# Moving a ScalarE copy behind the next turn's first gate eviction in an LSTM kernel

### Which function is being tuned?

```python
h = relu(einsum('ts,bsh->bth', adj, x @ Wg0 + bg0))
h = relu(einsum('ts,bsh->bth', adj, h @ Wg1 + bg1))
for p in range(1, MAX_SKIP + 1):
    nw = Tv // p
    wins = h[:, :nw * p, :].reshape(Bv * nw, p, Hd)
    last = _lstm_last(Wih[p-1], Whh[p-1], bih[p-1], bhh[p-1], wins)
    h = h.at[:, jnp.arange(nw) * p + (p - 1), :].set(last.reshape(Bv, nw, Hd))
# one LSTM step: i, f, g, o = split(x_t @ Wih.T + h @ Whh.T + bias)
#   c = sigmoid(f) * c + sigmoid(i) * tanh(g);  h = sigmoid(o) * tanh(c)
```

### What was edited?

`even_tokens(g)` is called in the next slot's `lstm_turn`, directly behind its first gate eviction, and no longer after turn g's tanh and the split pieces of slot g. The copy itself and its waits are the same, and only ACT's list changes. As the turn behind a p = 1 turn always exists, all 16 copies are still made.

```diff
@@ -614,6 +614,15 @@
                 act.wait_ge(agg_mm, n + 1)
                 nc.scalar.activation(agg[i][0][:, :], ps[:, :], ACT.Copy).then_inc(agg_hi, 1)
 
+            def even_tokens(g):
+
+                r, chain, p, step, sub, nb = TURNS[g]
+                act.wait_ge(h_done, g + 1)
+                if r > 0:
+                    act.wait_ge(turn_mm, batch_of(r - 1, chain, sub) + 1)
+                nc.scalar.activation(h32[:, chain, 0::2, sub], cell[:, tile_of(g), 0:T // 2], ACT.Copy)\
+                    .then_inc(even_done, 1)
+
             def lstm_turn(g):
 
                 r, chain, p, step, sub, nb = TURNS[g]
@@ -635,6 +644,9 @@
                                          ACT.Tanh if gt == G_GATE else ACT.Sigmoid,
                                          bias=gate_bias[:, 4 * (p - 1) + gt:4 * (p - 1) + gt + 1])\
                         .then_inc(gates_act, 1)
+
+                    if j == 0 and g > 0 and TURNS[g - 1][2] == 1:
+                        even_tokens(g - 1)
                 if p >= 3 and step + 1 < p:
                     act.wait_ge(h_done, STATES_AT[r, chain, p])
                     act.wait_ge(even_done, EVEN_AT[r, chain])
@@ -644,20 +656,9 @@
                 nc.scalar.activation(gate[:, tile_of(g), G_GATE, 0:size], cell[:, tile_of(g), 0:size], ACT.Tanh)\
                     .then_inc(tanh_ready, 1)
 
-            def even_tokens(g):
-
-                r, chain, p, step, sub, nb = TURNS[g]
-                act.wait_ge(h_done, g + 1)
-                if r > 0:
-                    act.wait_ge(turn_mm, batch_of(r - 1, chain, sub) + 1)
-                nc.scalar.activation(h32[:, chain, 0::2, sub], cell[:, tile_of(g), 0:T // 2], ACT.Copy)\
-                    .then_inc(even_done, 1)
-
             for slot in range(N_SLOTS):
                 lstm_turn(slot)
                 for splits in (True, False):
-                    if not splits and TURNS[slot][2] == 1:
-                        even_tokens(slot)
                     for kind, n in PRE_AFTER[slot]:
                         if (kind in SPLITS) == splits:
                             if splits:
```

### What did one profiled run look like?

The page is one execution under the profiler, slowest core; times in us unless marked ns, Lnnn a source line. Parts: engine busy times, 40 slices in busy tenths (PEclk is TensorE's granted clock), DMA queues, the critical chain, the costliest instruction groups (busy, mean ns, idle before and its releaser), DMA issues.

```text
span 572.9 us, 8138 instructions
## 1 busy us (share of the span) xinstructions
PE 514.4 (90%) x2761; PEld 439.0 (77%) x2761; DVE 423.3 (74%) x974; ACT 355.6 (62%) x679; POOL 194.6 (34%) x299
## 2 busy tenths in 40 slices
PE   3998999698989999999999999999869998895866
PEld 3787778597988788989987889899657898773546
DVE  3656666787876888778568887775686888877867
ACT  2544755464568666667586666676766777446864
POOL 5402003413310457137003562350033515146941
PEclk9999899798999999999999999999999999998997
DMA  8300020000001110202021101010730000500007
GB/s 233 100 19 2 0 93 18 2 18 1 20 18 38 55 38 37 76 1 74 1 93 54 40 37 57 1 55 1 292 131 18 19 2 20 189 32 0 1 2 293
DMA packets 17838, 31.22 MB, mean 54 GB/s; under 512 B 1498, under 2 KB 6020, under 8 KB 17796
## 3 DMA queue, kind: packets, MB, share of 16 engines
q1 hardware_dynamic: 16804, 30.17, 15.5%
q10 hardware_dynamic: 992, 0.52, 0.3%
HBM read 19.16 MB, written 11.53 MB: 54 GB/s over the span
## 4 chain that ended last, share of the span: by engine, by line
PE 48%; issue 21%; DVE 11%; POOL 9%; ACT 6%; POOLq 3%; DMA 1%; DVEq 0%; ACTq 0%
PE gate_ps L1086 10%; PE gate_ps L1087 9%; PE gate_ps L1088 9%; PE pre_ps L1087 4%; PE pre_ps L1088 4%; PE pre_ps L1086 4%; POOL x_pre L368 3%; PE post_ps L1086 3%; POOL z_back L423 3%; PE post_ps L1088 2%; PE post_ps L1087 2%; POOLq L366 2%; ACT gate L644 2%; ACT gate L634 1%; DVE cell L929 1%
## 5 line engine op out<-in xcount | busy, mean ns | idle before, releaser
L634 ACT ACTIVATE gate<-gate_ps,gate_bias 128x256 f32<-128x256 f32 (+2 forms) x312 | 164.8, 564 | 46.6 <-PE gate_ps L1088 44.9
L1086 PE MATMUL gate_ps<-by_class_hi,wih_hi 128*128 128x256 f32 (+2 forms) x264 | 86.3, 327 | 12.9 <-POOL by_class_lo L387 7.2
L644 ACT ACTIVATE gate<-cell 128x512 f32<-128x512 f32 (+2 forms) x88 | 45.3, 515 | 69.2 <-DVE cell L924 35.9
L1088 PE MATMUL gate_ps<-by_class_lo,wih_hi 128*128 128x256 f32 (+2 forms) x264 | 84.5, 320 | 0.0
L1087 PE MATMUL gate_ps<-by_class_hi,wih_lo 128*128 128x256 f32 (+2 forms) x264 | 84.4, 320 | 0.0
L1086 PEld LDWEIGHTS gate_ps<-by_class_hi,wih_hi 128*128 128x128 f32 x264 | 50.7, 192 | 20.1 <-POOL by_class_lo L387 8.1
L1086 PE MATMUL gate_ps<-hstep_hi,whh_hi 128*128 128x256 f32 (+2 forms) x192 | 60.8, 317 | 0.0
L1087 PE MATMUL gate_ps<-hstep_hi,whh_lo 128*128 128x256 f32 (+2 forms) x192 | 60.7, 316 | 0.0
L1088 PE MATMUL gate_ps<-hstep_lo,whh_hi 128*128 128x256 f32 (+2 forms) x192 | 60.6, 315 | 0.0
L387 POOL TENSOR_TENSOR by_class_lo<-h,by_class_hi 128x256 fp32r<-128x256 f32 (+1 forms) x40 | 35.4, 892 | 58.4 <-ACT by_class_hi L642 58.4
L358 POOL TENSOR_TENSOR ln_pre<-mv_pre,eps 128x4 f32<-128x4 f32 x16 | 5.1, 316 | 144.7 <-DVE mv_pre L796 144.7
(11 more groups left out here) (310 smaller groups left out, 1375.2 us busy)
## 6 DMA issues: line engine op xcount, KB each, us to landing
x_pre<-in_x SPq DMA_DIRECT2D x16, 256.0 KB, 2.7
x<-in_x SPq DMA_DIRECT2D x16, 256.0 KB, 2.8
z_spill<-z_ring SPq DMA_DIRECT2D x8, 512.0 KB, 2.7
z_back<-z_spill SPq DMA_DIRECT2D x8, 512.0 KB, 6.7
x_spill<-x SPq DMA_DIRECT2D x12, 256.0 KB, 2.1
x_back<-x_spill SPq DMA_DIRECT2D x1, 3072.0 KB, 11.0
out<-x_back SPq DMA_DIRECT2D x12, 256.0 KB, 2.1
x<-in_adj SPq DMA_DIRECT2D x1, 1024.0 KB, 6.5
```

Source lines behind the costliest of these rows:

```text
L634: nc.scalar.activation(gate[:, tile_of(g), gt, 0:size], gate_ps[k % GATE_BANKS][:, 0:size], ACT.Tanh if gt == G_GATE else ACT.Sigmoid, bia ...
L644: nc.scalar.activation(gate[:, tile_of(g), G_GATE, 0:size], cell[:, tile_of(g), 0:size], ACT.Tanh)\
L1086: nc.tensor.matmul(ps, w[0], m[0], start=start, stop=False)
L1088: return nc.tensor.matmul(ps, w[0], m[1], start=False, stop=stop)
```

### How fast was the old version?

| | before |
|---|---|
| median of 3 runs | 573.43 us |
| profiled execution: time / span | 574.75 us / 572.9 us |
| PE busy | 514.4 us (90%) |
| DVE busy | 423.3 us (74%) |
| ACT busy | 355.6 us (62%) |
| gate evictions, L634, 312 times | 164.8 us, mean 564 ns |
| tanh of the cell, L644, 88 times | 45.3 us, 69.2 us idle before, of which 35.9 us until DVE's L924 |
| chain that ended last | PE 48%, issue 21%, DVE 11%, POOL 9%, ACT 6% |

### What happened to the run time?

New time over old: 1.0057, so slower.

The changed kernel takes 576.76 us (median of 22 runs, 574.72 to 579.02), against 573.18 us for the kernel before in the same series (22 runs, 571.51 to 578.04). The ratio is 1.0057, 95% interval 1.004 to 1.0075: about 3.3 us slower by that ratio (the medians differ by 3.6 us).

The account below looks back on a forecast made before the run. TensorE was taken as nearly always busy, with turns a relay over ACT and DVE. Delays of 0.4 us in two middle rounds and 0.2 in the first, less 0.1, made 0.9, absorbed to 0.8: 573.4 + 0.8 = 574.2 us, range 571.8 to 576.0.

Parts of the forecast that it names:

- A gain arrives only where the next cell product waits for ACT: First four turns of a round: moving the copy gains only if cell product L929 waits for ACT; most of 6.1 us off path.
- The assumption that the third and fourth turns of all rounds gain nothing: Third and fourth turns, all rounds: cell product starts straight behind DVE's splits without idle time, as at 183.58 in round two.
- At the second turn of a round the change works the wrong way: Middle rounds' second turn: TensorE paces the first gate, the copy precedes the second eviction, cell product about 0.4 us later each.
- 0.2 us more in the first round, about 0.1 us won back elsewhere: Smaller terms of the sum: 0.2 us of delay in the first round, about 0.1 us regained elsewhere.
- 0.9 us more, "or 0.8 us after some absorption": Whole kernel: 0.4 us in each middle round, 0.2 us in the first, 0.1 us regained; 0.8 us after absorption.
- The strongest way to a slower kernel: All eight copies after first and fourth turns each hold back the relay 0.46 us, 3.7 us, 577.1 us; slower 0.20.

### Why was the prediction wrong: a delay of under 1 us was right, but TensorE's clock added about 2.5 us?

The forecast was 574.2 us, no change, with a range up to 576.0; 576.76 us were measured, ratio 1.0057.

**The main cause.** Moving the copy makes the last round begin 0.7 to 1.05 us late (in two traces) and wins back 0.3 us in it, 0.4 to 0.8 us of net order. The rest of the 3.3 us, 2.5 us or a little more, is put down to TensorE's granted clock, which now falls to half behind waits where it mostly did not before. All 22 executions of the changed kernel have a mean granted clock of 0.975 or less (0.9723 on average), and 68 of 81 executions of the kernel before lie above that (0.9776 on average); 0.0053 of 575 us is 3.0 us, the most that this difference can cost by this estimate. In the profiled executions two half-clock stretches in the last round cost 1.6 and 1.5 us, at 426 and 481 us, where the order of work hadn't changed. They follow from when the last round's waits come, and not from the copies. Counted from an earlier half-clock stretch that all traces have (near 139 us), the matmul behind the first wait started at 285.35 us in the changed kernel and at 285.19 us in the kernel before; over nine traces the starts from 285.20 to 286.94 us had a fall behind them, and those up to 285.19 us and at 287.77 us had none. And with no copy moved, but a first gate evicted twice in the second turn of three rounds (1.6 us of delay, of which 1.35 us reached the last round), the kernel takes 576.9 us, ratio 1.0065; with the change and 2.4 us of further delay it takes 575.6 us, ratio 1.0046, no more than without, and both stretches are gone from the trace.

**A gain arrives only where the next cell product waits for ACT, so most of ACT's 6.1 us of idle time is off the path.** Right in the main. ACT's idle time ahead of the copy fell from 6.1 to 0.2 us, and the only gains are 0.13 us in a turn of the first round and 0.31 us over the last round's relay. DVE, with the splits behind each state, set the start of the other cell products. The assumption that the third and fourth turns of all rounds gain nothing missed in the last round: there each of them won 0.13 us, as DVE's cell product had started 0.1 us later behind its splits and now follows them at once.

**At the second turn of a round the change works the wrong way, by about 0.4 us in each of the two middle rounds.** Right, in mechanism and size: 0.36 us in each, at the second turn. TensorE paces the first gate there, so it couldn't be evicted earlier, and the copy that had filled the time of that multiplication was put ahead of the second gate. With the copy moved behind the second and third turns only, and left in place behind the first and fourth, the 0.36 us are 0.00 and the kernel takes 572.8 us, ratio 0.9986, which can't be told from before.

**0.2 us more in the first round, about 0.1 us won back elsewhere.** Both too small turn by turn: 0.45 us in turns 2 to 5 of the first round (its fifth turn, whose gates also come late, adds to its second), and 0.31 us won in the last. In the traces 0.1 to 0.4 us is given back later in the first round. The errors partly cancel, and the net delay of 0.4 to 0.8 us lies at the forecast or somewhat below it.

**0.9 us more, "or 0.8 us after some absorption".** This is the step that failed. It let a delay pass to the end one to one or shrink, at a fixed TensorE clock, and so had no term for the clock. The delay itself did shrink a little, as forecast. The page of the profile of the kernel before showed that the clock isn't fixed: a mean of 0.976 in the profiled execution, slices of 8 and 7 in the row of the clock, and two waits of TensorE in the last round, 2.83 and 1.92 us, behind which it stayed at full speed. The same two waits, unchanged in length, are followed by a fall once they come at another moment. The Trainium skill, "TensorE: Matmul & The Clock Gate", "What's actually happening", says that a hardware monitor sets the clock by how busy TensorE has been recently, and that its window of observation runs freely, so that one kernel is measured differently from run to run. The traces agree as far as they reach: the same wait of 2.83 us is followed by half clock in the changed kernel (matmuls of 0.63 us for 0.39 us) and by none in the kernel before and in the changed kernel delayed by 2.4 us. But the executions of one kernel keep together: in the traces of three kernels in which the relay of the first three rounds is hardly delayed (the kernel before, the same with four spare matmuls, and the one with the copy moved behind the second and third turns), that wait ended within 0.02 us of the same moment, counted from the half-clock stretch near 139 us.

**The strongest way to a slower kernel: eight delays of 0.46 us behind the first and fourth turns, 3.7 us, 577.1 us.** Nearly the right time, by the wrong road. Only the second turns of the middle rounds and the first round were delayed, 1.2 us in sum; the copies behind the fourth turns of the middle rounds cost nothing measurable. The remaining 2.5 us, the clock, were in none of the ways that the prediction named. That 577.1 us is close to what was measured is luck.

**What stays open.** How the cost of the clock divides over the places is not settled. With spare matmuls in the last round's waits, which kept the clock at full speed there in both traces, the old order gained 1.3 us as well, and the new order still took 2.5 us more than the old (574.4 against 571.9 us), where 0.4 us had been expected. The order accounts for 0.4 to 0.8 us of that, and the lower mean clock (0.9771 against 0.9803) for at most 1.8 us by estimate; in those two traces it stood in a half-clock stretch in the first round, which only one of them has and of which a good part is given back within the round, and in the tail. How often each place is struck can't be had from one trace of each kernel, and why the executions of one kernel keep so closely to the same moments wasn't tried.

### What carries over to other kernels?

Filling an engine's idle time is worth what the next consumer was waiting for: ask first whether the piece that you move in front could start earlier (here TensorE paced it in some turns), and whether the piece that you move back had been free where it stood. In a kernel that keeps TensorE nearly dense with a few waits of 2 to 3 us, a delay of under 1 us far ahead can cost 3 us, as it did here, since it moves those waits to moments at which the clock falls. Count the matmuls in equal windows and compare the granted clock before explaining such a difference by order, and put a range of about 3 us around any small shift.

### What did the runs show of the hardware?

- The same wait of TensorE, 2.81 to 2.83 us, was followed by full clock in the kernel before, with the copy moved in the last round alone, and with the change and 2.4 us of delay, and by a stretch at half clock with the change, and with the copy moved in the first three rounds. A wait of 1.92 us was enough for a fall in the changed kernel. The falls in the last round cost 1.6 us and 1.5 us.
- Whether the clock fell went by the moment at which the wait ended, counted from an earlier half-clock stretch: no fall at 284.84 to 285.19 us, a fall in all five traces from 285.20 to 286.94 us, none at 287.77 us.
- At half clock a matmul of 512 columns took 0.63 us in the trace instead of 0.39 us. TensorE shows as fully busy in both, 6.00 of 6.00 us; only the number of matmuls, 21 for 27, and the granted clock tell.
- Added work was free in places. 0.9 us of spare matmuls in one turn moved nothing at all, and 3.9 us in the same turn moved the later turns by 2.4 us and left the changed kernel's time at 575.6 us, with 576.8 us without them.
